# The gated layer computed beside the next sequence's attention, and 32 KDA passes in one block without barriers

## What was changed

In `ffn` the loop and its barriers go: all 8 sequences are written out in one block, and each of the 8 slots of a sequence holds one attention group of sequence b and one gated tile of sequence b-1, in this order on PE: `scores(i)`, `up(u)`, `turn(i-1)`, `down(u-1)`, `pv(i-2)`. The projections of sequence b+1 come between the last steps of sequence b's attention. The scores have one PSUM buffer in place of two, and gate and up products one each (two in the last sequence). SiLU becomes x(tanh(x/2)+1)/2: a Tanh on ACT and two vector operations where there was one, so that Exp and Tanh share one function table. The values' copy `x_seq` goes. In `kda` all 32 passes stand in one block per engine; each semaphore counts on over the passes (`at(sem, value)`), and the waits that replace a barrier are added (`if turn.index:`). The diff, cut to its core:

```diff
+        ps_s = psum(g, 1, GH * SEQ).rearrange("p (j k) -> p j k", j=GH)
+        ps_pt = psum(g, 5, GH * QT * P).rearrange("p (j c q) -> p j c q", j=GH, c=QT)
+        ps_ot = psum(g, 7, KD * SEQ).rearrange("p (k n) -> p k n", k=KD)
...
+        ps_y = [psum(g, 0, SEQ), psum(g, 4, SEQ)]
...
+        def ps_gate(u):
+            return psum(g, 1 if u >= (BATCH - 1) * FFN_T and u % 2 else 3, SEQ)
+
+        def ps_up(u):
+            return psum(g, 1 if u >= (BATCH - 1) * FFN_T and u % 2 else 3, 2 * SEQ)[:, SEQ:]
+
+        def keys(i):
+            return i % GROUPS // FQ + 1
...
+                nc.scalar.preload_act_table_set(EXP_TANH)
...
-        with nc.Fori(0, BATCH) as b:
-            with nc.Block() as block:
-                @block.tensor
-                def _(pe):
...
+        with nc.Block() as block:
...
+                def scores(i):
+                    b, q, t = i // GROUPS, i % GROUPS // FQ, i % FQ
+                    pe.wait_ge(m.q_in_sb, b + 1)
+                    pe.wait_ge(m.k_in_sb, b + 1)
+                    if i > 0:
+                        pe.wait_ge(m.masked_ready, i)
+                    w = keys(i) * P
+                    for j in (0, 2, 1, 3):
+                        tile, row = head_at(t, j)
+                        rows = slice(32 * row, 32 * row + 32)
+                        last = nc.tensor.matmul(ps_s[:, j, 0:w], qt[rows, tile, q * P:(q + 1) * P],
+                                                kt[rows, tile, 0:w], start=True, stop=True)
+                    last.then_inc(m.scores_ready, 1)
+
+                def turn(i):
...
+                def up(u):
+                    b, f = u // FFN_T, u % FFN_T
+                    if u >= 1:
+                        pe.wait_ge(m.h_ready, u - 1 if u > (BATCH - 1) * FFN_T else u)
+                    own = slice(f * P, (f + 1) * P)
+                    for k in range(KD):
+                        nc.tensor.matmul(ps_up(u), w_up[:, k, own], n.xn[:, k, cols(b)], start=k == 0,
+                                         stop=k == KD - 1)
+                    for k in range(KD):
+                        nc.tensor.matmul(ps_gate(u), w_in[:, k, own], n.xn[:, k, cols(b)], start=k == 0, stop=False)
+                    pe.wait_ge(m.mod_in_sb, b + 1)
+                    nc.tensor.matmul(ps_gate(u), low_b[:, own], mod[:], start=False, stop=True).then_inc(m.gu_ready, 1)
+
+                def down(u):
+                    f = u % FFN_T
+                    pe.wait_ge(m.h_ready, u + 1)
+                    for k in range(KD):
+                        last = nc.tensor.matmul(ps_y[k], w_down[:, f, k * P:(k + 1) * P], h[:, u % 2],
+                                                start=f == 0, stop=f == FFN_T - 1)
+                    last.then_inc(m.down_done, 1)
+
+                queries(0)
+                key_rows(0)
+                values(0)
+                for b in range(BATCH + 1):
+                    here, before = b < BATCH, b > 0
+                    for s_ in range(GROUPS):
+                        i, u = b * GROUPS + s_, (b - 1) * FFN_T + s_
+                        if here:
+                            scores(i)
+                        if before:
+                            up(u)
+                        if here and s_ >= 1:
+                            turn(i - 1)
+                        if before and s_ >= 1:
+                            down(u - 1)
+                        if here and s_ >= 2:
+                            pv(i - 2)
+                    if before:
+                        down(b * FFN_T - 1)
+                    if here:
+                        end = (b + 1) * GROUPS
+                        pv(end - 2)
+                        if b + 1 < BATCH:
+                            queries(b + 1)
+                        turn(end - 1)
+                        low(b)
+                        pv(end - 1)
+                        turn_shares(b)
+                        if b + 1 < BATCH:
+                            key_rows(b + 1)
+                        modulate(b)
+                        if b + 1 < BATCH:
+                            values(b + 1)
+
+            @block.scalar
+            def _(act):
+                def query_copy(b):
+                    act.wait_ge(m.q_ready, b + 1)
+                    nc.scalar.activation(qt[:], ps_q, ACT.Copy).then_inc(m.q_in_sb, 1)
+
+                def key_copy(b):
+                    act.wait_ge(m.k_ready, b + 1)
+                    nc.scalar.activation(kt[:], ps_k, ACT.Copy).then_inc(m.k_in_sb, 1)
+
+                def exps(i):
+                    q, t, w = i % GROUPS // FQ, i % FQ, keys(i) * P
+                    act.wait_ge(m.nmax_ready, i + 1)
+                    if i >= 3:
+                        act.wait_ge(m.pt_ready, i - 2)
+                    for j in range(GH):
+                        slot = t * GH + j
+                        last = nc.scalar.activation(p[:, i % 3, j, 0:w], sm[:, i % 2, j, 0:w], ACT.Exp, scale=scale,
+                                                    bias=nmax[:, i % 2, j:j + 1], accum_out=sums[:, q, slot:slot + 1])
...
+                def modulate(b):
+                    act.wait_ge(m.mod_ready, b + 1)
                     nc.scalar.activation(mod[:], ps_mod, ACT.Tanh).then_inc(m.tanh_ready, 1)
...
+                def half_gate(u):
+                    act.wait_ge(m.gu_ready, u + 1)
+                    if u >= 2:
+                        act.wait_ge(m.half_ready, u - 1)
+                    nc.scalar.activation(gate[:, u % 2], ps_gate(u), ACT.Tanh, scale=0.5).then_inc(m.gate_ready, 1)
...
+                def maxima(i):
+                    q, w = i % GROUPS // FQ, keys(i) * P
+                    dve.wait_ge(m.scores_ready, i + 1)
+                    if i >= 2:
+                        dve.wait_ge(m.probs_ready, i - 1)
+                    own = sm[:, i % 2, :, 0:w]
+                    nc.vector.tensor_tensor(own, ps_s[:, :, 0:w], mask[:, q, 0:w].unsqueeze(1).to_broadcast([P, GH, w]),
+                                            ALU.add).then_inc(m.masked_ready, 1)
+                    dve.wait_ge(m.masked_ready, i + 1)
+                    nc.vector.tensor_reduce(nmax[:, i % 2], own, AX, ALU.max).then_inc(m.max_ready, 1)
+                    dve.wait_ge(m.max_ready, i + 1)
+                    nc.vector.tensor_scalar(nmax[:, i % 2], nmax[:, i % 2], -scale, None,
+                                            ALU.mult).then_inc(m.nmax_ready, 1)
...
+                def modulate(b):
+                    dve.wait_ge(m.tanh_ready, b + 1)
                     nc.vector.scalar_tensor_tensor(mod[:], mod[:], MOD_SCALE, ps_low, ALU.mult,
                                                    ALU.mult).then_inc(m.mod_in_sb, 1)
-                    for f in range(FFN_T):
-                        dve.wait_ge(m.gate_ready, f + 1)
-                        if f >= 2:
-                            dve.wait_ge(m.down_done, f - 1)
-                        nc.vector.tensor_tensor(h[:, f % 2], gate[:, f % 2], ps_u[f % 2],
-                                                ALU.mult).then_inc(m.h_ready, 1)
-                    dve.wait_ge(m.down_done, FFN_T)
+
+                def gated(u):
+                    dve.wait_ge(m.gate_ready, u + 1)
+                    if u >= 2:
+                        dve.wait_ge(m.down_done, u - 1)
+                    nc.vector.scalar_tensor_tensor(h[:, u % 2], gate[:, u % 2], 1.0, ps_gate(u), ALU.add,
+                                                   ALU.mult).then_inc(m.half_ready, 1)
+                    dve.wait_ge(m.half_ready, u + 1)
+                    nc.vector.scalar_tensor_tensor(h[:, u % 2], h[:, u % 2], 0.5, ps_up(u), ALU.mult,
+                                                   ALU.mult).then_inc(m.h_ready, 1)
+
+                def residual(b):
...
-
-
+
+                values(0)
+                for b in range(BATCH + 1):
+                    here, before = b < BATCH, b > 0
+                    for s_ in range(GROUPS):
+                        if here:
+                            maxima(b * GROUPS + s_)
+                        if before:
+                            gated((b - 1) * FFN_T + s_)
+                    if before:
+                        residual(b - 1)
+                    if here:
+                        widen(b)
+                        outputs(b)
+                        modulate(b)
+                        if b + 1 < BATCH:
+                            values(b + 1)
+                dve.wait_ge(m.x_done, KD * BATCH)
+        s.barrier()
 
...
+        EACH_PASS = dict(
+            w_front_in=16, w_out_in=16, beta_in=16, rate_e=1, rate_ready=1, dec_ready=1, dec_in_sb=1, clipped=1, e_ready=1,
+            head_ready=2, head_read=4, proj_ready=1, proj_read=2, conv_ready=3, silu_ready=3, sq_ready=2, ss_ready=2,
...
+            out_ready=2, x_done=2)
+        a_pass = {x.num: EACH_PASS[key] for key, x in (*m.items, *n.items) if key in EACH_PASS}
+        turn = Turn()
+
+        def at(sem, value):
+
```

(141 more changed lines are left out.)

494 lines of the change are left out of this document (271 added, 223 removed).

## What the kernel has to compute

```python
def _L0_ffn_ref(hidden_states, ln1_w, ln2_w, Wq, Wk, Wv, Wo, A, B, W_in_base, W_up_base, W_down):
    x = _rmsnorm(hidden_states, ln1_w)
    attn = _attention(x, Wq, Wk, Wv, Wo)          # 16 heads of 16, causal
    mod = MOD_SCALE * jnp.tanh(attn @ A)
    h = _rmsnorm(residual, ln2_w)
    gate_pre = h @ W_in_base.T + mod * (h @ A) @ B
    gate = jax.nn.silu(gate_pre)
    up = h @ W_up_base.T
    mlp_out = gate * up @ W_down.T                # inner width 1024
    return residual + mlp_out

def _L1_attn_a_ref(...):                          # KDA
    q, k, v = (_conv_silu(x @ W, conv) for W, conv in ...)
    g = -jnp.exp(A_log)[None, None, :, None] * _softplus_stable(g_raw)
    def step(state, inp):
        state = state * jnp.exp(g_i)[..., None]
        inner = jnp.einsum('bhk,bhkv->bhv', k_i, state)
        state = state + jnp.einsum('bhk,bhv->bhkv', b_i[..., None] * k_i, v_i - inner)
        o_i = jnp.einsum('bhk,bhkv->bhv', q_i, state)
        return (state, o_i)
    o = o * rstd * norm_w * jax.nn.sigmoid(g_out)
    return o.reshape(b, t, KD) @ Wo

x = x + _L0_attn_a_ref(_layernorm(x), ...)        # stage 1, rwkv7
x = x + _L0_ffn_ref(_layernorm(x), ...)           # stage 2, ffn
x = x + _L0_attn_b_ref(_layernorm(x), ...)        # stage 3, rglru
x = x + _L0_ffn_ref(_layernorm(x), ...)           # stage 4, ffn
x = x + _L1_attn_a_ref(_layernorm(x), ...)        # stage 5, kda
x = x + _L1_ffn_ref(_layernorm(x), ...)           # stage 6, mixture of experts
x = x + _L1_attn_b_ref(_layernorm(x), ...)        # stage 7, gqa
x = x + _L1_ffn_ref(_layernorm(x), ...)           # stage 8, mixture of experts
```

## Baseline

| | before |
|---|---|
| median of 3 runs | 6643.49 us (6639.04 to 6646.93) |
| span of the profiled execution, its own time | 6647.8 us |
| PE busy | 5714.2 us (86%) |
| PE weight loads busy | 3756.8 us (57%) |
| DVE busy | 3169.6 us (48%) |
| ACT busy | 2831.9 us (43%) |
| POOL busy | 2288.6 us (34%) |
| instructions | 126185 |
| instruction queues q8 and q14 | 5.88 MB and 0.69 MB |

### Profiler output for the unedited kernel

One profiled execution on the slowest core, in us unless ns is written; L12 is line 12 of the kernel. 1 busy time (PEld: TensorE's weight loads), 2 busy tenths in 40 slices (PEclk: granted clock), 3 DMA queues, 4 the chain that ended last, 5 costly groups with the idle time before them and its releaser, 6 DMA issues. The chain is left out here.

```text
span 6647.8 us, 126185 instructions
## 1 busy us (share of the span) xinstructions
PE 5714.2 (86%) x53008; PEld 3756.8 (57%) x53008; DVE 3169.6 (48%) x4553; ACT 2831.9 (43%) x5153; POOL 2288.6 (34%) x1583
## 2 busy tenths in 40 slices
PE   6888798865889868888888888888899988889999
PEld 5776566543666436666665666666444446664444
DVE  5555433334333247666666766666411135564111
ACT  2323333444344345555555555555411146663111
POOL 4444000001000037666666666666422210002222
PEclk8988788877887889999999999999899998889999
DMA  0000000000000000000000000000111100002111
GB/s 27 2 2 33 0 0 0 14 0 31 0 0 0 2 23 21 17 16 23 16 16 23 16 16 16 23 16 16 75 42 40 42 27 0 0 0 93 42 40 46
DMA packets 60565, 136.36 MB, mean 21 GB/s; under 512 B 11638, under 2 KB 24054, under 8 KB 58842
## 3 DMA queue, kind: packets, MB, share of 16 engines
q1 hardware_dynamic: 60122, 129.79, 5.8%
HBM read 127.26 MB, written 2.50 MB: 20 GB/s over the span
## 5 line engine op out<-in xcount | busy, mean ns | idle before, releaser
L599 PE MATMUL ps<-moe_xn_all,moe_w 128*128 128x512 f32 x1792 | 808.3, 594 | 1.6 <-DVE moe_h L712 1.6
L712 DVE TENSOR_TENSOR moe_h<-moe_silu,ps 128x512 f32<-128x512 f32 x224 | 153.9, 687 | 935.8 <-ACT moe_silu L654 928.7
L599 PEld LDWEIGHTS ps<-moe_xn_all,moe_w 128*128 128x128 f32 x1792 | 340.3, 191 | 424.4 <-issue 421.6
L1539 DVE SCALAR_TENSOR_TENSOR kda_cv<-kda_pre,kda_w_front,kda_cv 128x1024 f32<-128x1024 f32 x297 | 561.1, 1907 | 1.4
L654 ACT ACTIVATE moe_silu<-ps 128x512 f32<-128x512 f32 x224 | 133.7, 597 | 986.1 <-PE ps L599 986.0
L1716 POOL TENSOR_TENSOR kda_g<-kda_g,kda_f 128x512 f32<-128x512 f32 x225 | 421.6, 1874 | 279.6 <-DVE kda_rows L1708 270.4
L555 POOL TENSOR_TENSOR moe_h<-moe_h,moe_cb 128x512 f32<-128x512 f32 x176 | 233.6, 1327 | 696.5 <-DVE moe_h L712 696.5
L609 PE MATMUL ps<-moe_h,moe_w 128*128 128x512 f32 x896 | 420.4, 592 | 0.0
L1427 PE MATMUL ps<-kda_xn_all,kda_w_front 128*128 128x512 f32 x808 | 374.4, 607 | 24.9 <-DMA kda_w_front<-in_Kw 22.5
L1708 POOL TENSOR_TENSOR kda_rows<-kda_q,kda_f 128x512 f32<-128x512 f32 x225 | 357.2, 1588 | 88.3 <-POOL kda_f L1717 52.8
L1798 PE MATMUL ps<-kda_x_sb,kda_t 64*64 64x32 f32 x5120 | 310.1, 221 | 0.0
(11 more groups left out here) (506 smaller groups left out, 12804.7 us busy)
## 6 DMA issues: line engine op xcount, KB each, us to landing
kda_col<-kda_beta SPq DMA_DIRECT2D x34, 512.0 KB, 4.1
moe_w<-in_Mw SPq DMA_DIRECT2D x6, 2816.0 KB, 19.6
moe_cb<-kda_beta SPq DMA_DIRECT2D x64, 256.0 KB, 3.1
kda_w_front<-in_Kw SPq DMA_DIRECT2D x34, 455.0 KB, 4.8
moe_cb<-kda_beta SPq DMA_DIRECT2D x32, 224.0 KB, 2.9
kda_w_out<-in_Kw SPq DMA_DIRECT2D x32, 192.5 KB, 4.7
moe_cb<-kda_beta SPq DMA_DIRECT2D x32, 192.0 KB, 2.8
moe_cb<-kda_beta SPq DMA_DIRECT2D x32, 160.0 KB, 2.7
```

The lines of the kernel that those rows point to most:

```text
L599: last = nc.tensor.matmul(ps_gu[u % 2][r], w13[:, k, i, r], n.xn[:, k, cols(c)], start=k == 0, stop=k == KD - 1)
L1539: ins = nc.vector.scalar_tensor_tensor(cv[i % 2][:], pre[i % 2][:, :, j:j + SEQ], w_vec(w, K_CONV + i * CONV + j), cv[i % 2][:], ALU.mult, ...
```

## Measured

Faster: a run takes 5.5% less time than it did.

| | before | after |
|---|---|---|
| median | 6641.34 us (4 runs, 6639.04 to 6646.93) | 6275.78 us (4 runs, 6272.03 to 6279.67) |
| ratio to before | | 0.9446 [0.9433, 0.9459] |
| profiled execution, its own span | 6647.8 us | 6270.3 us |

A forecast was written before the change was run, and what follows sets the result against it. PE was taken to bound both changed stages. From 6643 us, 200 for ffn and 225 for KDA (161 of gaps plus some 80 of clock, less 15) were subtracted, giving 6218 us, 6110 to 6340 in 8 of 10 cases.

The forecast's parts named there:

- PE is busy nearly all of an ffn sequence and the overlap fills its waits: ffn: tiles of sequence b-1 fill PE's waits in sequence b's attention; of 7.7 us idle about 2 stay, giving 5.7.
- DVE's second operation for each gated tile: ffn: the added vector operation should hide, as ACT and DVE are busy 30 and 25 of 75 us.
- The clock stays up in the attention if PE stays dense: ffn attention: with PE dense, 22.4 us of matmul at half speed become 11.2 in each overlapped sequence.
- Size of the ffn gain: Two ffn stages: 14 overlapped sequences at 17 us make 238 us, taken as 200 as the clock may not hold everywhere.
- The gaps at the KDA passes come back: KDA: PE gets back the 161 us that pass at the barriers and loop ends.
- The clock behind those gaps: KDA pass start: 1.8 us on PE's first matmuls and 0.8 on those behind, 32 times, some 80 us.
- POOL and DVE give back 15 us: KDA pass start: POOL and DVE come closer to PE, so 15 us is subtracted, leaving 225 us.
- The two mis-sized terms: The forecast's gains by kind of stage: 200 us for ffn and 225 us for KDA.
- The strongest case against: ffn: attention keeps the clock at half, gated tiles inside double, adding 390 us; about 6790 us; slower had chance 0.03.

## Afterwards

### Why the prediction was right, with two errors that partly cancelled

The main cause of the 366 us: the matrix engine sets the time in both kinds of changed stage, and the change gave it back idle time and clock. In the profiled executions, which lie 377 us apart, the two ffn stages won 242 us, of which 182 are the overlap of the gated layer with the next sequence's attention. The KDA stage won 135 us, of which 26 are the hardware loop, 58 the clearing of the semaphores and 51 the barriers.

- **PE is busy nearly all of an ffn sequence and the overlap fills its waits: right.** Idle time of 7.7 us in a sequence was to fall to about 2; it fell to 1.6 in one and to 1.8 on average. DVE's second operation for each gated tile hid, as forecast: DVE is busy 26.2 of 56.3 us.
- **The clock stays up in the attention if PE stays dense: it stayed up, and was wrongly discounted; why it did is not shown.** 24 us of a sequence had run at a granted clock of 0.51. In the overlapped sequences the clock is 1.00, and PE's busy time in one went from 67.6 to 54.7 us. With the gated layer put behind its attention again, still without loop and barrier, the attention ran at 0.60 and the kernel took 6451 us, 175 more. So the overlap is the cause. But the reason given, a dense PE, is too simple: in the kernel before, PE was busy 13.8 of 14.0 us in one stretch of an attention and ran at 0.50. Which part of the added gated tiles holds the clock up, no run separates. The Trainium skill (TensorE: Matmul & The Clock Gate, Part 1) describes the throttled rate as the default, which activity releases; the step from 0.51 to 1.00 agrees, the stretch just named doesn't follow from it.
- **Size of the ffn gain.** The sum had 17 us for each of 14 overlapped sequences, 238 in all, cut to 200 in case the clock didn't hold. 242 were measured, so the cut was the error. That 238 came so close is in part luck: each overlapped sequence won 18 us on average, and the first attention and the last gated layer of a stage, which stay alone, took 11 us more than one sequence before.
- **The gaps at the KDA passes come back: right.** 161 us were forecast and 149 came; the other 12 are the entry to the first pass and the end of the last one, which no change between passes removes. The 149 were three things in one row: 3.3 us for a barrier, 0.6 more where it cleared the semaphores (and more half-clock time behind it), about 4 more at a turn of the hardware loop.
- **The clock behind those gaps: right at the place named, too large in sum.** 80 us were forecast. PE's first matmuls of a pass and those behind them won 82 us, but PE's busy time over all passes fell by only 61, since the clock now falls for some 4 us in 14 of the passes, behind a new wait of 1.93 us.
- **POOL and DVE give back 15 us: this step failed.** The forecast saw that they would come closer to PE at the start of a pass and gave no working for the size. PE's idle time outside the gaps rose by 80 us, 74 of them in the wait for the masked scores of DVE (101 to 175 us). With barriers put back between the written-out passes, the gap of 3.3 us returned 31 times, yet the kernel lost only 52 us, since that wait fell to 110. The gap had been time in which DVE and GpSimd finished the pass before. The rows needed for it were in the trace before: at the start of a pass DVE has its a-rows (2.0 us), a convolution tap (2.5 us), a diagonal copy and the first masks in one queue and finishes the masks about 7 us in. PE needed them only 8.3 us in; at full clock it is ready for them after 5.8.
- **Why this wait isn't simply moved.** DVE has gapless work from 2.5 us into a pass on, for over 20 us. With the first masks ahead of the a-rows and the tap the kernel took 6338 us, with the tap put behind the second masks 6437, and with the tap left out 6302, which isn't clear of noise against 6276. Each time small waits went and one of 2.4 to 4.4 us stood in their place, and behind most of them (26 of 31, 31 of 31, 25 of 31) the clock fell to half. In the profiled executions of these three kernels PE's busy time over the passes rose by 99, 152 and 111 us. The kernel after has three waits of 1.0, 0.8 and 1.9 us there and keeps its clock at 0.99 on average.

The two mis-sized terms, 42 us too little for ffn and 90 too much for KDA, make 48 us of the 58 by which the forecast was too low; most of the rest is that the profiled pair lies 11 us further apart than the medians. The total fell inside the range because the two errors have opposite signs. The strongest case against, that the attention's own work holds the clock at half and the gated tiles double inside it, is excluded by the clock of 1.00 in the overlapped sequences.

What stays open: how much of DVE's lateness at the start of a pass is GpSimd's doing. The first tap takes 2.54 us there, before the change too (2.51), and 1.27 us at its fastest. Between the masks of the first and the second level, four DVE operations took 1.96, 0.68, 0.67 and 1.67 us, where they had taken 1.43, 0.69, 0.69 and 0.68. The Trainium skill (SBUF — State Buffer, SBUF: two separate sides) says that a DVE operation with two SBUF inputs and a GpSimd operation that reads SBUF exclude each other for whole instructions; the doubled tap fits that, but no run here took GpSimd's work away.

### What to carry to other kernels

Price a barrier by what the other engines do in its gap: what PE stands idle, the engine behind it uses to catch up, so the gain is the gap less the new wait at the first hand-overs from that engine, plus what the clock gives (here, for each pass, 4.6 us of gap less 2.5 of new waits plus 1.9 of clock made 4.0). Where PE bounds, count matmul time at the granted clock of the stretch and look for other PE work to fill the waits of a thin stage, as that returned more by clock than by idle time. In this kernel several short waits were cheaper than one longer one, so check the clock after reordering the engine that PE waits for.

### What the runs showed of the hardware

- Granted clock after a wait of PE in the KDA passes: behind the waits of 1.93 us of the kernel after, matmuls ran at the lower level in 14 of 31 cases, for about 4 us; behind waits of 2.4 us in 26 of 31, behind 2.86 us in 25 of 31 and behind 4.4 us in 31 of 31, in these three runs for up to 20 us and more. Behind a barrier gap of 3.25 us they ran wholly at the higher level in 10 of 31 cases, behind one of 3.9 us in none.
- A busy PE can still run at the lower level: 13.8 of 14.0 us busy at 0.50 in an attention alone, 54.7 of 56.3 us busy at 1.00 with the gated tiles in between.
- One DVE operation of 2.5 us less in each KDA pass cut PE's waits for DVE's masks by 32 us and raised PE's busy time by 111 us, by the clock, in the execution profiled.
- An all-engine barrier between two written-out blocks left PE idle for 3.3 us, one that clears the semaphores for 3.9 us, and a turn of the hardware loop about 4 us more (7.9 us at the longest).
- Writing out 32 passes and 16 sequences raised the instruction queue q8's traffic from 5.88 to 6.32 MB, and no wait for code shows on PE in the passes after the first.
